# A one-hot lookup in 16-bit types, with the 16 places innermost

**Profiler page.** One profiled execution on the slowest core, in us unless ns is written; L12 is line 12 of the kernel. 1 busy time (PEld: TensorE's weight loads), 2 busy tenths in 40 slices (PEclk: granted clock), 3 DMA queues, 4 the chain that ended last, 5 costly groups with the idle time before them and its releaser, 6 DMA issues.

```text
span 13411.6 us, 274905 instructions
## 1 busy us (share of the span) xinstructions
PE 11085.9 (83%) x54665; PEld 7591.7 (57%) x55683; DVE 9703.7 (72%) x47162; ACT 7347.5 (55%) x23105; POOL 8773.5 (65%) x8651
## 2 busy tenths in 40 slices
PE   5888888888888888888888888888888888888888
PEld 3555555555555555555555555555555555555555
DVE  5777777777777777777777777777777777777776
ACT  3555555555555555555555555555555555555555
POOL 4766666666666666666666666666676666666666
PEclk8988899899898898988989988889888998889898
DMA  4443434344343443434443444344434443443443
GB/s 113 102 100 98 102 97 102 97 101 100 97 102 97 102 100 100 100 98 100 100 100 100 101 99 103 98 100 101 100 100 100 99 103 98 101 100 100 102 99 89
DMA packets 1313854, 1340.32 MB, mean 100 GB/s; under 512 B 276201, under 2 KB 1139405, under 8 KB 1278989
## 3 DMA queue, kind: packets, MB, share of 16 engines
q1 hardware_dynamic: 1034268, 761.16, 22.4%
q0 software_dynamic: 277744, 558.79, 17.2%
HBM read 1241.17 MB, written 77.74 MB: 98 GB/s over the span
## 4 chain that ended last, share of the span: by engine, by line
PE 48%; DVE 29%; issue 11%; DVEq 6%; ACT 5%; ACTq 0%; DMA 0%; SPq 0%; POOL 0%
PE dense_ps L1321 16%; PE pair_ps L1310 5%; PE kv_ps L1344 5%; DVE tile_store L985 4%; PE pair_ps L1308 4%; PE turn_ps L1390 3%; PE turn_ps L1373 2%; DVE onehot L925 2%; DVE onehot L922 2%; DVE bars L844 2%; DVE pos L860 2%; DVE rest L862 2%; DVE tile_store L980 2%; PE turn_ps L1386 1%; DVEq L921 1%
## 5 line engine op out<-in xcount | busy, mean ns | idle before, releaser
L466 POOL DMA_INDIRECT rows<-in_kv_table,row_index x8192 | 8324.1, 1016 | 4351.0 <-issue 3081.6
L1321 PE MATMUL dense_ps<-pair_weight,table 128*128 128x256 f32 x16384 | 4806.6, 420 | 0.7 <-ACT pair_weight L654 0.7
L654 ACT ACTIVATE pair_weight<-pair_ps 128x512 f32<-128x512 f32 x4096 | 2441.0, 596 | 2842.4 <-PE pair_ps L1310 2745.4
L1321 PEld LDWEIGHTS dense_ps<-pair_weight,table 128*128 128x128 f32 x16384 | 3113.1, 211 | 364.6 <-ACT pair_weight L654 1.7
L674 ACT ACTIVATE rows<-rows,weight 128x128 f32<-128x128 f32 x8192 | 2806.2, 394 | 15.8 <-DMA rows<-in_kv_table,row_index 6.0
L1310 PE MATMUL pair_ps<-tile_store,sel 96*128 96x256 bf16 x8192 | 1712.5, 293 | 148.3 <-issue 129.9
L844 DVE TENSOR_TENSOR bars<-rankB,countB 128x1024 bf16<-128x1024 bf16 x2048 | 1404.5, 686 | 37.3 <-issue 10.1
L1308 PE MATMUL pair_ps<-bars,barred 128*128 128x512 bf16 x3078 | 1304.2, 424 | 52.1 <-issue 38.2
L1310 PEld LDWEIGHTS pair_ps<-tile_store,sel 96*128 96x128 bf16 x8192 | 858.4, 105 | 657.8 <-issue 192.4
L1344 PE MATMUL kv_ps<-C,rows 128*128 128x128 f32 x8192 | 1176.1, 290 | 0.0
L1344 PEld LDWEIGHTS kv_ps<-C,rows 128*128 128x128 f32 x8192 | 996.9, 149 | 155.1 <-issue 104.2
(11 more groups left out here) (204 smaller groups left out, 16870.3 us busy)
## 6 DMA issues: line engine op xcount, KB each, us to landing
tile_store<-z_dram SPq DMA_DIRECT2D x512, 512.0 KB
tile_store<-piece_dram SPq DMA_DIRECT2D x2048, 96.0 KB
rows<-in_kv_table,row_index POOLq DMA_INDIRECT x8192
rankB<-code_dram SPq DMA_DIRECT2D x2048, 64.0 KB
countB<-code_dram SPq DMA_DIRECT2D x2048, 32.0 KB
piece_dram<-pieces SPq DMA_DIRECT2D x256, 192.0 KB
code_dram<-code SPq DMA_DIRECT2D x256, 64.0 KB
emb<-in_emb,index_cur POOLq DMA_INDIRECT x390
```

The costliest lines, as they stand in the source:

```text
L466: return nc.gpsimd.indirect_dma_start(out=dst, out_offset=None, in_=table, in_offset=bass.IndirectOffsetOnAxis(ap=index, axis=0))
L654: nc.scalar.activation(pair_weight[:, k % 2, :], pair_ps[k % 2][:, :], ACT.Exp).then_inc(pair_weight_ready, 1)
L1321: last = mm(dense_ps[:, 0:COLS], table[:, d, 2 * k + jh, :], pair_weight[:, k % 2, COLS * jh:COLS * (jh + 1)], start=(k == 0 and jh == 0), ...
```

**Timings so far.**

| | before |
|---|---|
| median of 3 runs | 13410.31 us (13409.8 to 13428.6) |
| the profiled execution's own time | 13413.44 us |
| its span | 13411.6 us |
| TensorE (PE) busy | 11085.9 us, 83% |
| VectorE (DVE) busy | 9703.7 us, 72% |
| ScalarE (ACT) busy | 7347.5 us, 55% |
| GpSimd (POOL) busy | 8773.5 us, 65% |

**Computes.**

```python
scores, idx = jax.lax.top_k(sim, 16)
idx0 = idx[0]
idx1 = idx[1] * 64
index = (idx0[..., :, None] + idx1[..., None, :]).reshape(b, n, 8, 256)
score = (scores[0][..., :, None] + scores[1][..., None, :]).reshape(b, n, 8, 256)
final_scores, pk_idx = jax.lax.top_k(score, 16)
final_indices = jnp.take_along_axis(index, pk_idx, axis=-1)
final_scores = jax.nn.softmax(final_scores, axis=-1)
...
ind = indices + offsets[None, None, :, None]     # + 4096 * head
k = jnp.einsum('bnhk,bnhkd->bnhd', kv_scores, keys_table[ind])
v = jnp.einsum('bnhk,bnhkd->bnhd', kv_scores, values_table[ind])
```

**Modification.** The compare and the multiply get their operands in 16-bit types, and the order of the two inner dimensions of `onehot` is swapped: before, 16 places of 50 pairs each; after, 50 pairs of 16 places each. The places are converted to bf16 once per head (`best_bf`), the row numbers to int16 once per head (`row_pairs`), and the numbers 0 to 49 are written out 16 times over at the start (`iota_bf`). The reduction still runs over the pairs, which now lie 16 elements apart.

```diff
-        onehot = sb("onehot", [TOK, TOP, PAIRS])
+        onehot = sb("onehot", [TOK, PAIRS, TOP], I16)
+        best_bf = sb("best_bf", [TOK, PAIR, TOP], BF16)
+        iota_bf = sb("iota_bf", [TOK, PAIRS, TOP], BF16)
+        row_pairs = sb("row_pairs", [TOK, PAIR, PAIRS], I16)
...
                         v.max_index(best_pos[:, s, 8:16], best[:, s, 8:16], pairs_rest[:, s, :])
+                    v.tensor_copy(row_pairs[:, :, :], pairs[:, :, 1, :])
                 elif j in (5, 6):
                     s = j - 5
-                    shape = [TOK, TOP, PAIRS]
-                    dve.drain()
-                    v.tensor_tensor(onehot[:, :, :], best_pos[:, s, :].unsqueeze(2).broadcast_to(shape),
-                                    iota.unsqueeze(1).broadcast_to(shape), ALU.is_equal)
-                    dve.drain()
-                    v.tensor_tensor(onehot[:, :, :], onehot[:, :, :], pairs[:, s, 1, :].unsqueeze(1).broadcast_to(shape), ALU.mult)
+                    shape = [TOK, PAIRS, TOP]
+                    dve.drain()
+                    if s == 0:
+                        v.tensor_copy(best_bf[:, :, :], best_pos[:, :, :])
+                        dve.drain()
+                    v.tensor_tensor(onehot[:, :, :], best_bf[:, s:s + 1, :].broadcast_to(shape), iota_bf[:, :, :], ALU.is_equal)
+                    dve.drain()
+                    v.tensor_tensor(onehot[:, :, :], onehot[:, :, :], row_pairs[:, s, :].unsqueeze(2).broadcast_to(shape), ALU.mult)
                     dve.drain()
                     with nc.allow_low_precision(reason="one row number and zeros: exact"):
-                        v.tensor_reduce(row_index[:, h, s, :], onehot[:, :, :], AX.X, ALU.add).then_inc(index_ready, 1)
+                        v.tensor_reduce(row_index[:, h, s, :], onehot[:, :, :].rearrange("p n k -> p k n"), AX.X, ALU.add).then_inc(index_ready, 1)
...
+            v.tensor_copy(iota_bf[:, :, :], iota.unsqueeze(2).broadcast_to([TOK, PAIRS, TOP]))
```

**Predicted.** TensorE was taken to lead the chain of waits with 48%, VectorE holding 29%. VectorE's 705 ns more per head made 180 us over 256 heads, 120 to 180 us arriving: 13,550 us, range 13,330 to 13,760.

**Effect.** Run time went up by 1.4%.

The changed kernel took 13601.09 us (median of 3 runs, 13590.09 to 13606.42) against 13410.31 us before: a ratio of 1.0136, 95% interval 1.0113 to 1.0159, 191 us more. Its profiled execution spans 13604.6 us.

The account below looks back on a forecast made before the run.

Parts of the forecast that it names:

- the sum itself: VectorE per gathered head: 2 x 500 - 295 = 705 ns more, 180 us over 256 heads; 120 to 180 us arrive.
- The compare gets faster by 415 ns: One-hot compare on VectorE: 16-bit operands take it from 992 to about 575 ns, saving 415 ns twice per gathered head.
- The multiply stays at 992 ns: One-hot multiply on VectorE: reads each row number 16 times at innermost step zero, so it was left at 992 ns.
- The two conversions: Added on VectorE per head: two conversions, about 267 and 196 ns, and a gap of some 75 ns.
- The strided reduction costs 500 ns more: One-hot reduction on VectorE: reading int16 32 bytes apart costs between 0 and 750 ns more; 500 taken.
- 16 bits bring the reduction nothing: One-hot reduction on VectorE: contiguous f32 already runs at 1.04 ns per element, so 16-bit types save nothing.
- A share of two thirds to all reaches the end: Of 180 us added on VectorE, two thirds to all lengthen the run: 120 to 180 us.
- Taking VectorE's time as the whole account: The forecast summed only VectorE's operations and gaps, 705 ns per head or 180 us, with no term for TensorE's clock.
- The way to the faster side: One-hot reduction's strided read is free: 75 us fall away, two thirds on the path, 13,360 us; chance of faster 0.32.

**Why the prediction was right, and which terms were off.**

The forecast was 13,550 us, 140 more than before, with slower as the likeliest side (0.60) and a range of 13,330 to 13,760; measured were 13,601, 191 more than before. The main cause is the strided read of the reduction, as forecast: 607 ns more, 512 times, 311 us of VectorE's time. The forecast counted 180 us of added VectorE time where 240 were measured. So the 191 us lie outside the 120 to 180 us that the sum itself gave, and within the stated range because that was 430 us wide and reached to both sides.

- **The compare gets faster by 415 ns: right.** It went from 992 to 580 ns. With all tensors in 16 bits and adjacent innermost elements it runs at 0.52 ns per element, and the repeated row of 16 costs nothing: from the 692 and 1225 ns of 1024 and 2048 elements 575 ns were expected for 800.
- **The multiply stays at 992 ns, since it reads each row number 16 times at a step of zero: right.** It took 993 ns. With the dimensions in the old order, where a whole row of 50 is repeated, the same int16 multiply took 576 ns; with the row numbers left in f32 and the step of zero it took 993 ns again. The Trainium skill (Vector Engine (DVE) Microarchitecture Reference, section 5.1) states the same: one element read 16 times by a two-source operation on 2-byte operands runs at one element per cycle, a row read again and again at two. The trace agrees, with 993 and 576 ns.
- **The two conversions (row numbers to int16, places to bf16) add 267 + 196 ns and a gap of 75 per head: right in size.** They took 292 + 181 ns, and the idle time grew by 74 ns per head.
- **The strided reduction costs 500 ns more: the mechanism was right, the size too small.** It went from 986 to 1593 ns, 607 more, or 0.76 ns per element. The 500 were a choice between 0 and 750 ns, bounds taken from a scattered read of PSUM and a scattered write of SBUF in the setup, so that they came near is in part luck; the 107 ns missing are 55 of the 60 us by which the sum fell short. The reduction is the main cause of the result: 512 reductions x 607 ns are 311 us of VectorE's time, against 211 us that the compare gives back, and the conversions with their gap, 140 us, make it some 240 us more in all. With the reduction reading contiguous int16, and everything else of the change kept but the order of dimensions, the kernel took 13,255 us, 346 us less than the change and 1.2% less than before. With the order of dimensions alone and f32 throughout, the reduction took 1494 ns and the kernel 13,615 us, 186 us above the one before.
- **16 bits bring the reduction nothing: right, and the type is not what made the kernel slow.** Contiguous int16 reduces at 986 ns, like contiguous f32. The Trainium skill (VectorE: DVE Perf Modes, the perf-mode tier table) has `tensor_reduce` at one element per cycle in bf16 and f32 alike; the trace agrees for int16.
- **A share of two thirds to all reaches the end: it held here, but not by its reasoning.** 193 us of some 240 are 0.8. The reason given was the share of the compare and the multiply in the chain of waits, 2% of the 3.8% that each takes of the span; that is about a half, and such a share says what stood on the path, not what more time would do. The way was shown by an added VectorE operation of 920 ns, read by nothing, behind the row numbers of each gathered head: the kernel took 13,601 us, the time of the change itself. So it is VectorE's queue in program order that counts, not that GpSimd gets the row numbers later. In the change TensorE waited 763 us for `headT`, the copies that stand behind the one-hot, and 521 before; all its waits together grew by 192 us, the whole difference of the spans. TensorE never waited for gathered rows, and ScalarE only 12 us.
- **Taking VectorE's time as the whole account: a step that held for this change only.** What TensorE does in the profiled executions splits each difference in two, its waits and the busy time of its same 54,665 matmuls; beside them stands the mean granted clock:

| kernel | span against before, us | TensorE's waits | its busy time | granted clock |
|---|---|---|---|---|
| the change | +193 | +192 | +4 | 0.897 (before 0.898) |
| the change with the old order of dimensions | -156 | -58 | -99 | 0.910 |
| the new order alone, in f32 | +221 | +212 | +12 | 0.894 |
| the two conversions alone, read by nothing | +173 | +71 | +106 | 0.892 |
| the operation of 920 ns behind the row numbers | +191 | +190 | +2 | 0.896 |
| the change without the row numbers' conversion | +282 | +144 | +144 | 0.890 |
| the places' conversion alone, read by nothing | +146 | +123 | +26 | 0.899 |

In the change the clock stayed as it was, so the sum needed no term for it. That was luck: the prediction did not weigh it, and for near neighbours the step would have failed. Without the int16 conversion of the row numbers the changed kernel has less work on VectorE and took 13,692 us, 91 more: its matmuls were busy 140 us longer than in the change and its waits 48 us shorter. The two conversions added alone to the kernel before brought 153 us for some 140 us of VectorE's time, the larger part of it in slower matmuls.
- **The way to the faster side was priced too low.** With the strided read free, 75 us were to leave VectorE and 50 the run (13,360 us). The kernel with 16-bit types and the old order of dimensions is close to that case: VectorE's rows got shorter by 68 us (213 less in the multiply, 3 more in the compare, 123 and 19 more for the conversions and their gap), and the run by 175 us against before (13,255 us). In its profiled execution, 156 us shorter, 99 of them are busy time of the matmuls.

The bad bargain is thus one of orientation. Once the types are 16 bits wide, swapping the two inner dimensions moves the faster rate of two elements at a time from the multiply to the compare (998 + 576 ns becomes 580 + 993, the same sum) and puts the stride into the reduction, 607 ns for nothing in return.

**What to carry to other kernels.**

A 16-bit elementwise operation on VectorE can be worth its conversions where every operand's innermost run is contiguous (here 416 ns saved per multiply, twice per head, against some 550 ns per head for two conversions and a gap); before the layout is turned for it, add up what each reader of the tile pays, the reduction above all, which gained nothing from 16 bits (986 ns either way) and lost 0.64 to 0.76 ns per element to a stride. An operation that stands in VectorE's queue ahead of a copy that TensorE waits for cost 0.7 to 0.8 of its time in three of these kernels, but 1.1 and 1.7 of it in two others, and the busy time of TensorE's matmuls moved by up to 144 us with the granted clock, either way. So in a kernel like this a change of about one per cent has to be measured, not summed.

**What the runs showed of the hardware that was not expected.**

- A reduction that reads at a step of 32 bytes in int16 costs 607 ns more for 800 elements, and one at 64 bytes in f32 508 ns more. The step and the type differ together here, so which of them makes the 99 ns is not shown. The Trainium skill (Vector Engine (DVE) Microarchitecture Reference, section 5.2) gives about 0.65 cycle per element for a stream that hops to another region of SBUF at every element, and more for small steps than for large ones. By its 0.65 cycle the reduction would pay 540 ns as an estimate; the two measurements lie on either side of it.
- The same 54,665 matmuls kept TensorE busy from 10,987 to 11,230 us over these kernels, while the mean granted clock went from 0.910 to 0.890. One stretch of 26 us at 0.82 of the clock got through 113 matmuls where 126 to 129 were done at 0.98 to 1.00. In the changed kernel, behind a wait of TensorE of 4.57 us, four matmuls took 1.91 us at a granted clock of 0.50 (1.2 GHz), and four like them 1.03 us some 5 us later at 1.00 (2.4 GHz).
- Taking 75 us of work off VectorE (the row numbers' conversion, 292 ns, 256 times) made the changed kernel 91 us slower; what ties it to the lower clock was not found. Adding the places' conversion to the kernel before cost 116 us for 65 to 70 us of work, with the clock as it was; the excess lies in TensorE's waits and is unexplained.
